# Rows of table 22 fetched one by one on ScalarE's queue, and loops of two pairs of tiles

### What is the reference?

```python
h = jax.nn.relu(dense @ W0 + b0)            # 13 -> 512
h = jax.nn.relu(h @ W1 + b1)                # 512 -> 256
b_mlp_out = h @ W2 + b2                     # 256 -> 128
emb = jax.vmap(lambda tbl, idx: tbl[idx])(emb_tables, emb_indices)
sparse = jnp.transpose(emb, (1, 0, 2))
T = jnp.concatenate([b_mlp_out[:, None, :], sparse], axis=1)   # 2048 x 27 x 128
Z = jnp.einsum('bnd,bmd->bnm', T, T)
row, col = jnp.triu_indices(27, k=1)
combined = jnp.concatenate([b_mlp_out, Z[:, row, col]], axis=1)
return combined @ Wp + bp                   # 479 -> 512
```

### What does the change do?

Table 22's rows of slot 1 in every second step (every fourth tile) are no longer gathered by GpSimd but fetched by 128 single-row DMAs of ScalarE into a buffer of their own, 32 in each of the four tiles of two steps, put between its copies as `FAR_ROWS` lists them for the seven groups. ScalarE loads 32 addresses at the head of each tile; VectorE works out the addresses at the start, from indices that SyncE loads by one more DMA. The loops of TensorE and ScalarE now hold two steps, run 4 times; the last step is no longer a shorter one of its own, so TensorE also makes 25 of the 50 one-hot pieces for a step that isn't there, with one-hots that VectorE makes from zeros.

```diff
@@ -50,6 +50,10 @@
     ROW_BYTES = 4 * D
     PICKED = TABLES - 1
     BY_ROW = PICKED - 2
+    FAR = PICKED - 3
+    PAIRED = 2
+    UNITS = STEPS // PAIRED
+    FAR_ROWS = [[[6, 5, 5, 6, 5, 5, 0], [6, 5, 5, 6, 5, 5, 0]], [[6, 5, 5, 6, 5, 5, 0], [8, 8, 8, 8, 0, 0, 0]]]
     PIECES = [(0, 2), (2, 13), (13, PICKED)]
     CUT = 125
     CUTS = VOCAB // CUT
@@ -73,8 +77,12 @@
     def group_tables(k):
         return range(k * GROUP, min(PICKED, (k + 1) * GROUP))
 
-    def pool_tables(s, k):
-        return [n for n in group_tables(k) if (s, n) != (ROW_SLOT, BY_ROW)]
+    def pool_tables(b, s, k):
+        return [n for n in group_tables(k) if (s, n) != (ROW_SLOT, BY_ROW) and (b, s, n) != (PAIRED - 1, ROW_SLOT, FAR)]
+
+    def gathers(j, b, s, k):
+        counts = [16 * len(pool_tables(z, s, k)) for z in range(PAIRED)]
+        return j * sum(counts) + sum(counts[:b + 1])
 
     ctx = ExitStack()
     with ctx:
...
@@ -312,16 +330,20 @@
                             mlp_block(i, k)
                             if k < SETS - AHEAD:
                                 hot_rows(i, (AHEAD + k) * SET, (AHEAD + k + 1) * SET)
-                        elif more:
+                        else:
 
                             hot_rows(i + 1, BESIDE * (k + 1), min(BESIDE * (k + 2), AHEAD * SET - 2))
-                        pe.wait_ge(gathered[s][k], 16 * len(pool_tables(s, k)) * (i + 1))
-                        if len(pool_tables(s, k)) < len(group_tables(k)):
+                        pe.wait_ge(gathered[s][k], gathers(u, b, s, k))
+                        if s == ROW_SLOT and BY_ROW in group_tables(k):
                             pe.wait_ge(near_gathered, 16 * P * (i + 1))
+                        far = (b, s) == (PAIRED - 1, ROW_SLOT) and FAR in group_tables(k)
+                        if far:
+                            pe.wait_ge(far_gathered, 16 * P * (u + 1))
 
                         pe.wait_ge((copied_dve, copied_act)[g % 2], GROUPS * i + g // 2 + 1)
                         for n in group_tables(k):
-                            mm = pe.transpose(trans_ps[g % 2][:, n % GROUP, :], rows[s][:, n, :], ident[:, :])
+                            src = far_rows[:, :] if far and n == FAR else rows[s][:, n, :]
+                            mm = pe.transpose(trans_ps[g % 2][:, n % GROUP, :], src, ident[:, :])
                         mm.then_inc(transposed, 1)
 
 
...
@@ -407,8 +429,19 @@
                         act.activation(vecT[s][:, :, 0], src[:, s * P:(s + 1) * P], ACT.Identity,
                                        bias=b2_sb[:, 0:1]).then_inc(mlp_copied, 1)
 
-            def step(i, more):
+            def far_load(j, first):
+                _, starts = nc.values_load_multi_w_load_instructions(
+                    far_start[:, bass.ds(j, 1), first:first + LOAD].rearrange("a b p -> a (b p)"),
+                    engines=[mybir.EngineType.Activation], min_val=0, max_val=(TABLES * VOCAB - 1) * ROW_BYTES,
+                    skip_runtime_bounds_check_because="clamped to its table's rows by VectorE")
+                return list(starts)
+
+            def step(u, b):
+                i = u * PAIRED + b
                 for s in range(SLOTS):
+                    row = (b * SLOTS + s) * LOAD
+                    act.wait_ge(far_step, 4)
+                    starts = far_load(u, row)
                     for k in range(GROUPS):
                         g = GROUPS * s + k
                         if s == 0:
...
@@ -428,6 +461,11 @@
                             for z in range(SLOTS):
                                 act.activation(vecT[z][:, :, 1 + PICKED], hot_ps[:, z * P:(z + 1) * P], ACT.Copy)\
                                     .then_inc(hot_copied, 1)
+                        for _ in range(FAR_ROWS[b][s][k]):
+                            start = starts.pop(0)
+                            act.dma_start(far_rows[row:row + 1, :].bitcast(u8),
+                                          table_bytes[:, bass.ds(start, ROW_BYTES)]).then_inc(far_gathered, 16)
+                            row += 1
                     act.wait_ge(turned, SLOTS * i + s + 2)
                     act.activation(prod[:, N:N + HALF, N - HALF:N], prod[:, 0:HALF, N - HALF:N], ACT.Copy)\
                         .then_inc(wrapped, 1)
@@ -445,9 +483,9 @@
                     act.dma_start(out_rows[bass.ds(SLOTS * i + s, 1), :, :].rearrange("a p n -> (a p) n"),
                                   out_sb[s][:, :]).then_inc(stored[s], 16)
 
-            with act.Fori(0, STEPS - 1) as i:
-                step(i, True)
-            step(STEPS - 1, False)
+            with act.Fori(0, UNITS) as u:
+                for b in range(PAIRED):
+                    step(u, b)
             for s in range(SLOTS):
                 act.wait_ge(stored[s], 16 * (STEPS + 1))
 
...
@@ -509,15 +561,16 @@
             dve.wait_ge(hot_loaded, 16)
             dve.wait_ge(cut_ready, 1)
             raw = hot_raw[:, :].rearrange("q (p i s) -> q i s p", i=STEPS, s=SLOTS)
+            dve.memset(hot_row[:, STEPS, :, :], 0.0).then_inc(hot_step, 1)
             for k, (a, b) in enumerate(((0, 1), (1, 4), (4, STEPS))):
                 part = hot_row[:, a:b, :, :]
                 under = scratch[:, 0:(b - a) * SLOTS * P].rearrange("q (i s p) -> q i s p", s=SLOTS, p=P)
                 dve.tensor_scalar(part, raw[:, a:b, :, :], last_row, floor, ALU.min, ALU.max).then_inc(hot_step, 1)
-                dve.wait_ge(hot_step, 3 * k + 1)
+                dve.wait_ge(hot_step, 3 * k + 2)
                 dve.tensor_scalar(under, part, zero, wrap, ALU.is_lt, ALU.mult).then_inc(hot_step, 1)
-                dve.wait_ge(hot_step, 3 * k + 2)
+                dve.wait_ge(hot_step, 3 * k + 3)
                 dve.tensor_tensor(part, part, under, ALU.add).then_inc(hot_step, 1)
-                dve.wait_ge(hot_step, 3 * k + 3)
+                dve.wait_ge(hot_step, 3 * k + 4)
                 if k == 0:
                     for q in range(RING):
                         hot_set(0, q)
...
@@ -540,11 +593,11 @@
                             dve.sem_inc(near_free, 1)
                         if s == 0 and k <= 2:
                             hot_set(i, AHEAD + RING + k)
-                        if s == 0 and 3 <= k <= 4 and more:
+                        if s == 0 and 3 <= k <= 4:
                             hot_set(i + 1, k - 3)
-                        if s == 1 and k in (0, 2, 3) and more:
+                        if s == 1 and k in (0, 2, 3):
                             hot_set(i + 1, {0: 2, 2: 3, 3: 4}[k])
-                        if s == 1 and k == 5 and more:
+                        if s == 1 and k == 5:
                             hot_set(i + 1, AHEAD)
                     dve.wait_ge(gram_done, SLOTS * i + s + 1)
                     src = bass.AP(tensor=gram_ps[:, :, :].tensor, offset=gram_ps[:, :, :].offset,
@@ -552,12 +605,7 @@
                     dve.transpose(prod[:, 0:N, :], src).then_inc(turned, 1)
                     dve.wait_ge(pairs_done, SLOTS * i + s + 1)
                     dve.tensor_copy(pairT[0:PAIRS, :, :], pair_ps[0:PAIRS, 0:CHUNKS, :]).then_inc(pairs_copied, 1)
-                if more:
-                    hot_set(i + 1, AHEAD + 1)
-
-            with dve.Fori(0, STEPS - 1) as i:
-                step(i, True)
-            step(STEPS - 1, False)
+                hot_set(i + 1, AHEAD + 1)
 
 
 # ---- launch: one core; inputs and outputs as the reference has them ----
```

More of the change, by code:

```diff
@@ L103, in recommender_kernel @@
         near_start = sb("near_start", [1, STEPS, P], i32)
+        far_clamped = sb("far_clamped", [1, UNITS, P])
+        far_wrapped = sb("far_wrapped", [1, UNITS, P])
+        far_start = sb("far_start", [1, UNITS, P], i32)
+        far_rows = sb("far_rows", [P, D])
         cut_i = sb("cut_i", [P, CUTS], i32)
@@ L106, in recommender_kernel @@
         hot_raw = sb("hot_raw", [P, BATCH], i32)
-        hot_row = sb("hot_row", [P, STEPS, SLOTS, P])
+        hot_row = sb("hot_row", [P, STEPS + 1, SLOTS, P])
         hot_table = sb("hot_table", [CUT, CUTS, D])
@@ L111, in recommender_kernel @@
         dense_sb = sb("dense_sb", [P, TILES, FEATURES])
-        denseT = sb("denseT", [FEATURES + 1, TILES * P])
+        denseT = sb("denseT", [FEATURES + 1, (TILES + SLOTS) * P])
         features = sb("features", [FEATURES + 1, SLOTS * P])
@@ L124, in recommender_kernel @@
         vecT = [sb(f"vecT{s}", [P, P, N]) for s in range(SLOTS)]
+        far_raw = vecT[1][0:1, :, :].rearrange("a p n -> a (p n)")[:, 0:BATCH].bitcast(i32)
         prod = sb("prod", [P, N + HALF, Q])
@@ L165, in recommender_kernel @@
         near_free = sem("near_free")
+        far_loaded = sem("far_loaded")
+        far_step = sem("far_step")
+        far_gathered = sem("far_gathered")
         denseT_done = sem("denseT_done")
@@ L212, in _ @@
             sp.dma_start(near_raw, indices[BY_ROW:BY_ROW + 1, :]).then_inc(near_loaded, 16)
```

(31 more changed lines are left out.)

### What does the profiler show before the change?

One profiled execution on the slowest core, in us unless ns is written; L12 is line 12 of the kernel. 1 busy time (PEld: TensorE's weight loads), 2 busy tenths in 40 slices (PEclk: granted clock), 3 DMA queues, 4 the chain that ended last, 5 costly groups with the idle time before them and its releaser, 6 DMA issues.

```text
span 515.8 us, 15614 instructions
## 1 busy us (share of the span) xinstructions
PE 436.2 (85%) x5728; PEld 320.0 (62%) x5728; DVE 220.6 (43%) x519; ACT 119.8 (23%) x197; POOL 373.1 (72%) x400
## 2 busy tenths in 40 slices
PE   4499795898979989898979889898979886897736
PEld 2378573576756767486756767585757765576333
DVE  7965343263544425263543425453544435251211
ACT  3002221122212322122212322122312322122221
POOL 6777777777777777777777777777777777777730
PEclk9789897999999999899999999999999999999666
DMA  9973343333334343433434343333434333343420
GB/s 239 243 136 53 55 79 52 73 59 52 72 54 73 53 75 54 73 55 53 75 52 77 52 72 56 71 55 57 73 52 75 52 75 52 54 76 55 67 38 22
DMA packets 23330, 36.92 MB, mean 72 GB/s; under 512 B 11824, under 2 KB 13744, under 8 KB 23183
## 3 DMA queue, kind: packets, MB, share of 16 engines
q0 software_dynamic: 12544, 25.72, 33.2%
q1 hardware_dynamic: 5492, 4.84, 4.0%
q10 hardware_dynamic: 5276, 6.13, 3.7%
HBM read 32.45 MB, written 4.19 MB: 71 GB/s over the span
## 4 chain that ended last, share of the span: by engine, by line
PE 38%; POOL 26%; issue 14%; SPq 14%; DVE 3%; ACT 3%; DMA 1%; POOLq 0%; ACTq 0%; DVEq 0%
POOL rows L255 26%; PE hot_ps L281 15%; PE gram_ps L336 7%; SPq L236 6%; PE out_ps L358 6%; PE trans_ps L324 4%; SPq L223 4%; PE mlp_ps L299 3%; PE mlp_ps L296 2%; DVE prod L552 2%; SPq L231 2%; ACT pairs L439 1%; PE pair_ps L348 1%; DVE pairT L554 1%; SPq L216 1%
## 5 line engine op out<-in xcount | busy, mean ns | idle before, releaser
L255 POOL DMA_INDIRECT rows<-in_L_rec_emb_tables_dram,row_idx x392 | 372.2, 950 | 121.5 <-issue 119.0
L281 PE MATMUL hot_ps<-hot,hot_table 125*128 125x256 f32 x800 | 201.8, 391 | 9.0 <-DVE hot L504 9.0
L281 PEld LDWEIGHTS hot_ps<-hot,hot_table 125*128 125x128 f32 x800 | 147.3, 194 | 47.5 <-issue 27.4
L504 DVE TENSOR_SCALAR hot<-hot_row,cut_row 125x256 f32 (+1 forms) x400 | 124.7, 377 | 38.1 <-PE hot_ps L281 35.5
L536 DVE COPY vecT<-trans_ps 128x512 f32<-128x512 f32 (+1 forms) x56 | 59.4, 1061 | 136.1 <-PE trans_ps L324 134.4
L420 ACT ACTIVATE vecT<-trans_ps 128x512 f32<-128x512 f32 (+1 forms) x56 | 60.4, 1079 | 107.1 <-PE trans_ps L324 105.0
L336 PE MATMUL gram_ps<-vecT 128*27 128x27 f32 x4096 | 58.5, 198 | 26.4 <-issue 8.1
L324 PE MATMUL trans_ps<-ident,rows 128*128 128x128 f32 x400 | 63.6, 278 | 15.5 <-DMA rows<-in_L_rec_emb_tables_dram,row_idx 9.4
L336 PEld LDWEIGHTS gram_ps<-vecT 128*27 128x27 f32 x4096 | 48.7, 108 | 40.6 <-issue 23.9
L324 PEld LDWEIGHTS trans_ps<-ident,rows 128*128 128x128 f32 x400 | 51.0, 144 | 28.0 <-issue 11.2
L358 PE MATMUL out_ps<-wp_pair,pairT 117*128 117x512 f32 (+1 forms) x96 | 51.4, 676 | 4.5 <-DVE pairT L554 4.5
(11 more groups left out here) (42 smaller groups left out, 108.3 us busy)
## 6 DMA issues: line engine op xcount, KB each, us to landing
rows<-in_L_rec_emb_tables_dram SPq DMA_DIRECT2D x1024, 0.5 KB
rows<-in_L_rec_emb_tables_dram,row_idx POOLq DMA_INDIRECT x392, 2.5
out_dram<-out_sb ACTq DMA_DIRECT2D x16, 256.0 KB, 2.8
hot_table<-in_L_rec_emb_tables_dram SPq DMA_DIRECT2D x5, 560.0 KB
hot_raw<-in_r_emb_indices_dram ACTq DMA_DIRECT2D x1, 1024.0 KB, 7.0
w_sb<-in_L_rec_W_dram ACTq DMA_DIRECT2D x1, 512.0 KB
wp_pair<-in_L_rec_Wp_dram SPq DMA_DIRECT2D x14, 26.0 KB
hot_table<-in_L_rec_emb_tables_dram SPq DMA_DIRECT2D x5, 65.0 KB
```

The lines of the kernel that those rows point to most:

```text
L255: pool.indirect_dma_start(out=rows[s][:, n, :], out_offset=None, in_=table_rows, in_offset=bass.IndirectOffsetOnAxis(ap=row_idx[:, n, t:t ...
L281: mm = pe.matmul(hot_ps[:, 0:SLOTS * P], hot_table[:, c, :], hot[0:CUT, c % (RING * SET), :], start=(c == 0), stop=(c == CUTS - 1))
L504: made = dve.tensor_scalar(hot[0:CUT, (q % RING) * SET + k, :], hot_row[0:CUT, bass.ds(i, 1), :, :].rearrange("q i s p -> q (i s p)"), cut ...
```

### What were the times without the change?

| | before |
|---|---|
| median of 3 runs | 517.83 us (515.98 to 518.05) |
| profiled execution: time, span of the core | 517.87 us, 515.8 us |
| PE busy | 436.2 us, 85% |
| POOL busy; idle between its gathers, without a releaser | 373.1 us, 72%; 119.0 us |
| DVE busy | 220.6 us, 43% |
| ACT busy | 119.8 us, 23% |
| chain that ended last | PE 38%, POOL 26%, issue 14%, SPq 14% |
| the chain's first long run of POOL pieces begins | 311.75 us |
| last gather issued, last store issued | 494.28 us, 513.31 us |
| PEclk over the slices | 0.9 to 1.0 mostly, 0.6 at the end |

### Did it help?

The kernel now needs 14.1% more time.

The changed kernel takes 590.6 us, median of 4 runs (588.18 to 593.15), against 516.91 us for the kernel before beside it: a ratio of 1.141 (95% interval 1.137 to 1.146). It is 73.7 us slower. The profiled execution took 590.27 us, its span 588.4 us.

What follows compares the result with a forecast made beforehand. TensorE was taken to set the pace, its 57.0 us step growing by 7.5 to 64.5 us, over GpSimd's 60.6. Step 0's 100 us, seven steps' 452 and 3 for last copy and store give 555 us, range 526 to 580.

Steps and rivals of the forecast that it cites:

- the first mechanism: On ScalarE, row fetches and address loads ahead of copies make TensorE's Gram matmuls begin late, taken as 7.5 us a step.
- Cost of a fetch: On ScalarE's queue each row fetch costs what it does on SyncE, 0.343 us.
- The load of addresses: On ScalarE, a load of 32 addresses in each tile, taken as 2.05 us as on SyncE.
- Delay in a step: TensorE's step of two tiles grows by 7.5 us, from 57.0 to 64.5 us, over GpSimd's 60.6.
- seven steps of 64.5 us: The steps after step 0, which ends at about 100 us: 64.5 us each, 452 us together.
- the 452: Forecast time in us of the seven steps after step 0, at 64.5 us each.
- GpSimd's four gathers: 4 of 392 gathers taken from GpSimd, 5 us, bringing the end to about 511 us if nothing else moved.
- The way to the other side: A row fetch costs ScalarE under 0.15 us and all fits its idle time: 512 us; chance of faster 0.14.

### Why was the prediction wrong?

The prediction said 555 us, 526 to 580; the kernel took 590.6 us, against 516.9 us before. The direction and the first mechanism were right, and a second one was missing.

**The main cause: row fetches in ScalarE's queue, ahead of copies that TensorE waits for.** The changed kernel without its fetches, with the loops kept, took 531.9 us, with no load of addresses in its trace either; with both it took 590.6 us, so 58.7 of the 73.7 us are theirs. The loads' part is estimated at 12 to 16 us, from about 1 us a tile (see below); the rest is the fetches'. With the fetches moved behind ScalarE's last copy of transposed rows in a tile and behind its packing of the pairs, where it waits for others, and done one tile ahead, it took 561.2 us. The work and the traffic were the same and 32 rows more; the place was worth 29 us. In the second tile of a step (slot 1), where TensorE's work up to the Gram matmuls lasts only 12 us, moving them brought the time of the tile from 28 to 32 us back to 24 to 26 us. Of the other 29 us, 8 are 32 fetches that stood ahead of ScalarE's first copy in that kernel, and much of the rest can be put down to the loads of addresses, which stayed at the head of each tile. The loads and half the fetches cost 17.9 us in a single run, and the second half 40.7 us more: with 16 in a tile the Gram matmuls of slot 1 came 1 us later, which the load alone brings too, and with 32 they came 4 to 8 us later.

**Cost of a fetch.** Taken over from SyncE's queue as 0.343 us; measured on ScalarE 5.63 us for 16, 0.35 us each. Right. The load of addresses was taken as 2.05 us and is 2.5 us. It isn't free: with the fetches moved away and the load left at the head of a tile, TensorE waited 0.96 us in slot 0 and 0.61 us in slot 1 for the copy behind it, and the Gram matmuls came about 1 us later in either slot. No run has the loads alone.

**Delay in a step.** The prediction took 7.5 us a step: some 6 us in slot 1, 2 us in slot 0, 2 us more in every second step for the landing of the last rows, less 3 to 4 us for fetches that run beside a copy. These terms do not give 7.5: they come to some 5.5 us on average, 62.5 us a step and 541 us in all. What was measured is more than they give. In an even step the Gram matmuls of slot 1 began 15.9 us after the copy of the last result (211.73 to 227.60), in an odd step up to 20.3 us, against 12.1 us: about 4 and 7.5 us late, 6 on average, where the terms less the time beside copies leave some 2.5 and 4.5. In slot 0 of the steps that don't follow a turn of the loop it was 24.0 us against 22.4. Fetches do start 0.07 us after a copy begins, and the last rows were waited for 2.71 us. So the kinds of delay were right, their sizes too low, and the 7.5 us were close partly by luck.

**The step that failed: the loop bodies were taken as free.** The prediction's sum "seven steps of 64.5 us" priced nothing for TensorE's and ScalarE's loops growing from one step to two; the seven steps took 483.7 us, 69.1 us each, 32 us over the 452. The loops without any address load or fetch of ScalarE's took 532.3 us, and 512.8 us when TensorE's loop alone was put back to one step: 19.4 us for TensorE's long body. It costs in two places. At each of the three turns TensorE pauses (without fetches its first transpose came 6.7 us after the last result's copy began, 2.8 us in the step that follows no turn, and more is lost where the clock falls): 10.9 us. And it stands in the midst of the Gram matmuls, 25.7 us in all without anything to wait for, against 4.5 with the one-step loop; the stretch from the first Gram matmul to VectorE's transpose is 14.9 us longer over seven steps. These two and some smaller ones add up to more than 19.4 us, since with the one-step loop GpSimd's gathers set the last three steps and hold TensorE 10.4 us. With 128 fetches in its body ScalarE pauses at the turn as well: 3.4 to 3.6 us of time without a releaser ahead of the load of addresses. The changed kernel with both loops written out took 564.0 us, inside the predicted range and 9 us from the predicted time; its seven steps took 454.2 us, 64.9 each. So 26.6 us of the miss of 35.6 us are the turns of the two loops and what follows on them. The pauses in the Gram matmuls stayed (22.8 us), in a kernel that came near the forecast all the same.

The Trainium skill, "Runtime: NRT & Kernel Launch", section "Instruction fetch mechanics", describes a mechanism: instructions are read ahead in blocks of 16 KiB, in sequence, into a store of 2048 instructions for TensorE and 512 for most others, and a taken branch to a target outside the current window of two pages waits for a fetch from memory. TensorE's counts agree: its instruction queue moved 54 blocks for 0.88 MB, 16 KB each, with the two-step loop, 48 of them after the first 100 us, and 6 with the one-step loop, none after; written out, with 46 blocks but no jump back, the pause at the turn was gone. ScalarE's blocks were smaller than the Trainium skill has them, 0.20 MB in 24, some 8 KB each, and here the measurement decides; there were 24 with 128 fetches in the body and 8 with 64. That the pauses in the Gram matmuls are waits for such blocks too is likely and not shown: in the kernel without fetches one block was read between 247 and 250.4 us, and TensorE stood there for 1.85 us.

**GpSimd's four gathers.** Said to be worth 5 us at best, reached only if ScalarE had room. They brought nothing: GpSimd, 26% of the chain that ended last before, was no longer on it, and waited 47 us for TensorE's transposes.

**The way to the other side**, a fetch under 0.15 us, is excluded by the 0.35 us. That 512 more small transfers slow the others was a rival too. The gathers' median time to landing did rise from 2.5 to 3.4 us, but it was 3.4 us as well in the kernels with the two-step loops and not one fetch, so it isn't the fetches that raised it. With the traffic kept and the fetches moved, slot 1 was back within 1 to 2 us of its length without them. A part in the 29 us that moving them left isn't excluded. The Trainium skill, "DMA: Bandwidth & Descriptors", section "Issuing engines are not separate DMA queues", says that issuing from several engines saves only the sequencer's time, "usually small relative to the DMA itself". Here that time weighed most: 128 issues of 0.35 us are 45 us of ScalarE's queue for every two steps, in exchange for one gather of 1.25 us, while TensorE waited 11.7 us in all for rows to land.

### What carries over to other kernels?

An engine at 23% busy is not free for DMA issues: its queue is in order, so what counts is the gap ahead of each copy that another engine waits for. Count each issue at its measured spacing, lay it beside the waits of that very stretch, and put issues behind the last copy that somebody needs, not between copies. When a loop body is made longer, price the turn of the loop as well: look at the instruction queues' blocks and at "issue" time, at the head of the body and inside its densest run of small matmuls, and change one engine's loop alone to see what it costs. A short last step isn't a gain in itself either: here the kernel with a full one was faster.

### What did the runs show of the hardware?

- With a loop body of two steps in place of one on TensorE the kernel took 19.4 us more. Its instruction queue read 48 blocks after the first 100 us where it had read none, 10.9 us went at the three turns and 14.9 us around the Gram matmuls. Written out, both loops took 26.6 us less in the changed kernel: the pauses at the turns were gone, and 22.8 us of pauses in the Gram matmuls stayed.
- On ScalarE the pause at the turn came with 128 single-row fetches in the body (24 instruction blocks) and not with 64 (8 blocks).
- A fetch on ScalarE's queue is issued while its copy still runs (0.07 us after the copy's start), at 0.35 us each; the next copy starts only behind the fetches ahead of it (285.42 us, behind 16 that took 5.63 us from 279.68).
- From no fetch to 256, with 16 loads of addresses, the kernel took 17.9 us more (one run), from 256 to 512 it took 40.7 us more.
- A load of addresses whose values nothing used was not in the program that ran: the trace has none.
- The load of 32 addresses took a median of 2.54 us on ScalarE and 2.04 us on SyncE.
- With one-hot matmuls for a step that doesn't exist, and no separate code for the last step, the whole was shorter: 512.8 us against 518.6 us beside it, with the granted clock of the last step at 1.00 in place of 0.80. Which of the two did it isn't shown.
